# The order of the small products in the cross-attention step of a one-core fused block

### Which function is being tuned?

```python
x = x + cross(layernorm(x), ctx)   # per sequence, 16 heads of 8:
#   score = q @ k.T / dk           # no softmax, so with G = ctx.T @ ctx
#   o = score @ v                  #   k.T @ v = Wk @ G @ Wv.T + biases
x = x + self_attention(layernorm(x))   # q + u_bias against k, q + v_bias against positions
x = x + experts(layernorm(x))
```

### What was edited?

In TensorE's cross step r, t and the sum of values (vs) come directly behind the q and k products, and m, v, positions and c stand together at the end, in this order. v writes a part of the second Gram bank while cross steps run (the old place after that), so that the next step's second Gram half waits for the copy of v. VectorE masks m between the second and third of four bias additions, copies v later, and adds ct last.

```diff
+        v_mid_ps_t = gram_bank[1][:, 2 * GW:2 * GW + P]
@@ VectorE, cross
-                if on(3):
-                    dve.wait_ge(m_ps, i - 2)
-                    dve.tensor_tensor(m_sb...)
                 if on(4):
                     ... yn
-                if on(7):
-                    dve.wait_ge(v_ps, i - 6)
-                    dve.tensor_copy(v_all..., v_ps_t)
                 if on(2):
                     dve.wait_ge(t_ps, i - 1)
-                    for b in range(BT): ... t_sb
+                    for b in range(2):
+                        add_value_bias(slot, b)
+                if on(3):
+                    dve.wait_ge(m_ps, i - 2)
+                    dve.tensor_tensor(m_sb...)
+                if on(2):
+                    for b in range(2, BT):
+                        add_value_bias(slot, b)
                     ... vs_sb
+                    ... rv_sb
+                if on(7):
+                    dve.wait_ge(v_ps, i - 6)
+                    dve.tensor_copy(v_all..., v_mid_ps_t if i - 7 + 5 < MERGE else v_ps_t)
                 if on(3):
                     ... ct_sb
-                if on(2):
-                    ... rv_sb
@@ TensorE, cross
                 if on(0):
+                    if on(6):
+                        pe.wait_ge(v_done, j - 5)
                     gram(1)
                     ... qt
                 if on(5):
                     ... q, k
-                if on(5):
-                    ... v, after y_done, ct_done, v_done
+                if on(0):
+                    pe.wait_ge(qt_done, j + 1)
+                    ... r, t, vs
                 if on(1):
                     ... m, after y_done, ct_done, t_done
-                if on(0):
-                    pe.wait_ge(qt_done, j + 1)
-                    ... r, t, vs
+                if on(5):
+                    if j < MERGE:
+                        v_to = v_mid_ps_t
+                    else:
+                        v_to = v_ps_t
+                        pe.wait_ge(y_done, TILES)
+                        pe.wait_ge(ct_done, TILES)
+                    ... v into v_to, after v_done
+                if on(POS_AT) and j < MERGE:
+                    positions(j - POS_AT)
                 if on(1):
                     pe.wait_ge(m_done, j)
-                    if on(5):
-                        pe.wait_ge(v_done, j - 4)
                     ... c
-                if on(POS_AT) and j < MERGE:
-                    positions(j - POS_AT)
@@ TensorE, attend, first step
+                        pe.wait_ge(v_done, TILES - 4)
```

More of the change, by code:

```diff
@@ L649, in mask_poison, with add_value_bias @@
                 dve.tensor_tensor(abo_row[:], bank[6][:, P:2 * P], ROW("abo"), ALU.add).then_inc(abo_set, 1)
+            def add_value_bias(slot, b):
+                dve.scalar_tensor_tensor(t_sb[:, slot, b, :], ROW("xbv"), g_sb[:, slot, b, D:GW],
+                                         t_bank[:, b * D:(b + 1) * D], ALU.mult, ALU.add).then_inc(t_done, 1)
             def cross(i, slot, on):
@@ L708, in cross @@
                     dve.tensor_scalar(ven[:, slot:slot + 1], mvn[:, slot, 1:2], 1.0, EPS, ALU.mult, ALU.add).then_inc(ven_done, 1)
-                if on(3):
-                    dve.wait_ge(m_ps, i - 2)
-                    dve.tensor_tensor(m_sb[:, other, :, :], m_ps_t.rearrange("p (b n) -> p b n", b=BT),
-                                      W("blk32").unsqueeze(1).broadcast_to([P, BT, 32]), ALU.mult).then_inc(m_done, 1)
                 if on(4):
@@ L717, in cross @@
                     dve.tensor_scalar(yn[:, slot, :], y_sb[:, slot, :], mvn[:, slot, 0:1], rsn[:, slot:slot + 1], ALU.subtract, ALU.mult).then_inc(yn_done, 1)
-                if on(7):
-                    dve.wait_ge(v_ps, i - 6)
-                    dve.tensor_copy(v_all[:, i - 7].rearrange("p b g n -> p (b g n)"), v_ps_t).then_inc(v_done, 1)
                 if is_step(i, 2):
@@ L724, in cross @@
                     dve.wait_ge(t_ps, i - 1)
-                    for b in range(BT):
-                        dve.scalar_tensor_tensor(t_sb[:, slot, b, :], ROW("xbv"), g_sb[:, slot, b, D:GW],
-                                                 t_bank[:, b * D:(b + 1) * D], ALU.mult, ALU.add).then_inc(t_done, 1)
+                    for b in range(2):
+                        add_value_bias(slot, b)
+                if on(3):
+                    dve.wait_ge(m_ps, i - 2)
+                    dve.tensor_tensor(m_sb[:, other, :, :], m_ps_t.rearrange("p (b n) -> p b n", b=BT),
+                                      W("blk32").unsqueeze(1).broadcast_to([P, BT, 32]), ALU.mult).then_inc(m_done, 1)
+                if on(2):
+                    for b in range(2, BT):
+                        add_value_bias(slot, b)
                     dve.wait_ge(vs_ps, i - 1)
                     dve.tensor_scalar(vs_sb[:, slot, :], vs_ps_t, xbv_n, None, ALU.add).then_inc(vs_done, 1)
+                    dve.wait_ge(vs_done, i - 1)
+                    dve.wait_ge(r_ps, i - 1)
+                    dve.tensor_tensor(rv_sb[:, slot, :].rearrange("p (b s) -> p b s", b=BT), r_ps_t.rearrange("p (b s) -> p b s", b=BT),
+                                      vs_sb[:, slot, :].unsqueeze(2).broadcast_to([P, BT, S]), ALU.mult).then_inc(rv_done, 1)
+                if on(7):
+                    dve.wait_ge(v_ps, i - 6)
+                    dve.tensor_copy(v_all[:, i - 7].rearrange("p b g n -> p (b g n)"),
+                                    v_mid_ps_t if i - 7 + 5 < MERGE else v_ps_t).then_inc(v_done, 1)
                 if on(3):
@@ L910, in cross @@
                     mm(k_ps_t, W("awk"), xnt[:, other, :], start=True, stop=True).then_inc(qk_ps, 1)
-                if on(5):
[L912 to L915, removed]
-                    for b in range(BT):
[L917 to L920, removed]
+                if on(0):
+                    pe.wait_ge(qt_done, j + 1)
+                    if on(1):
+                        pe.wait_ge(rv_done, j)
+                    mm(r_ps_t, bk_heads[:], qt[:, slot, :], start=True, stop=True).then_inc(r_ps, 1)
+                    if on(1):
+                        pe.wait_ge(t_done, BT * j)
+                    for b in range(BT):
+                        if b % 2 == 0:
+                            pe.wait_ge(g_done, 2 * j + 1 + b // 2)
+                        last = mm(t_bank[:, b * D:(b + 1) * D], g_sb[:, slot, b, 0:D], W("xwv"), start=True, stop=True)
+                    last.then_inc(t_ps, 1)
+                    mm(vs_ps_t, W("xwv"), g_sb[:, slot, :, D], start=True, stop=True).then_inc(vs_ps, 1)
                 if on(1):
@@ L929, in cross @@
                     last.then_inc(m_ps, 1)
-                if on(0):
-                    pe.wait_ge(qt_done, j + 1)
-                    if on(1):
-                        pe.wait_ge(rv_done, j)
-                    mm(r_ps_t, bk_heads[:], qt[:, slot, :], start=True, stop=True).then_inc(r_ps, 1)
-                    for b in range(BT):
[L936 to L940, removed]
+                if on(5):
[5 more added lines that the diff above has]
+                        pe.wait_ge(ct_done, TILES)
+                    if on(6):
+                        pe.wait_ge(v_done, j - 5)
+                    for b in range(BT):
+                        for h in range(HG):
+                            last = mm(v_to[32 * h:32 * h + 32, 32 * b:32 * b + 32], xnt[:, other, S * b:S * b + S],
+                                      W("awv")[:, 32 * h:32 * h + 32], start=True, stop=True)
+                    last.then_inc(v_ps, 1)
+                if on(POS_AT) and j < MERGE:
+                    positions(j - POS_AT)
                 if on(1):
                     pe.wait_ge(m_done, j)
-                    if on(5):
-                        pe.wait_ge(v_done, j - 4)
                     pe.nop(nofuse=True)
```

### Where does the old version spend its time?

One profiled execution on the slowest core, in us unless ns is written; L12 is line 12 of the kernel. 1 busy time (PEld: TensorE's weight loads), 2 busy tenths in 40 slices (PEclk: granted clock), 3 DMA queues, 4 the chain that ended last, 5 costly groups with the idle time before them and its releaser, 6 DMA issues.

```text
span 465.3 us, 18885 instructions
## 1 busy us (share of the span) xinstructions
PE 434.3 (93%) x7202; PEld 339.0 (73%) x7202; DVE 352.5 (76%) x1457; ACT 218.9 (47%) x613; POOL 245.2 (53%) x465
## 2 busy tenths in 40 slices
PE   6999999999999999998788988887799999999996
PEld 6988999988888888885445556655377677777775
DVE  6777777776677667766546678774699999999994
ACT  1123444444554445443557777675244444444442
POOL 6746666656655565554646477772234444333341
PEclk8899999999999999998769999998699999999999
DMA  4886333355434568442336563200000000000000
GB/s 150 246 224 186 98 97 97 96 139 151 114 115 150 160 186 239 129 138 53 103 101 176 154 179 107 83 4 3 0 14 17 19 18 18 12 19 18 20 18 23
DMA packets 50410, 45.09 MB, mean 97 GB/s; under 512 B 3793, under 2 KB 42385, under 8 KB 50193
## 3 DMA queue, kind: packets, MB, share of 16 engines
q1 hardware_dynamic: 49920, 43.79, 32.8%
q10 hardware_dynamic: 400, 0.10, 0.1%
HBM read 31.19 MB, written 10.58 MB: 90 GB/s over the span
## 4 chain that ended last, share of the span: by engine, by line
PE 88%; issue 3%; DVE 3%; ACT 2%; DMA 2%; POOL 1%; SPq 1%; ACTq 0%; DVEq 0%; POOLq 0%
PE psum L1065 8%; PE psum L868 7%; PE psum L1054 6%; PE psum L1055 6%; PE psum L869 6%; PE psum L938 6%; PE psum L969 4%; PE psum L990 4%; PE psum L1009 4%; PE psum L1043 3%; PE psum L1051 3%; PE psum L1015 3%; PE psum L934 3%; PE psum L918 3%; PE psum L1025 3%
## 5 line engine op out<-in xcount | busy, mean ns | idle before, releaser
L482 POOL TENSOR_TENSOR arena<-arena,half 128x1 f32<-128x1 f32 x32 | 17.5, 548 | 84.0 <-DVE arena L832 84.0
L868 PE MATMUL psum<-arena 128*128 128x129 f32 x256 | 53.1, 289 | 0.1
L726 DVE SCALAR_TENSOR_TENSOR arena<-row_sb,arena,psum 128x128 f32<-128x128 f32 x128 | 36.8, 382 | 17.0 <-PE psum L938 16.9
L869 PE MATMUL psum<-arena 128*128 128x129 f32 x256 | 49.5, 274 | 0.0
L474 POOL TENSOR_TENSOR arena<-arena 128x512 f32<-128x512 f32 x32 | 33.5, 1047 | 27.6 <-issue 14.7
L426 POOL TENSOR_TENSOR arena<-arena,half 128x1 f32<-128x1 f32 x32 | 17.5, 548 | 52.1 <-DVE arena L685 52.1
L505 ACT ACTIVATE pos_st<-psum 128x512 f32<-128x512 f32 x32 | 19.1, 597 | 52.8 <-PE psum L969 52.7
L1065 PE MATMUL psum<-w_sb,arena 128*128 128x128 f32 x320 | 41.1, 275 | 1.7 <-ACT arena L585 1.7
L868 PEld LDWEIGHTS psum<-arena 128*128 128x128 f32 x256 | 40.4, 198 | 1.1 <-DMA arena<-piece_scratch 0.3
L1065 PEld LDWEIGHTS psum<-w_sb,arena 128*128 128x128 f32 x320 | 38.4, 192 | 3.2 <-ACT arena L585 2.2
L869 PEld LDWEIGHTS psum<-arena 128*128 128x128 f32 x256 | 38.9, 192 | 0.0
(11 more groups left out here) (149 smaller groups left out, 1243.7 us busy)
## 6 DMA issues: line engine op xcount, KB each, us to landing
arena<-in_ctx_main SPq DMA_DIRECT2D x32, 512.0 KB
pos_scratch<-pos_st SPq DMA_DIRECT2D x32, 256.0 KB, 3.0
pos_sb<-pos_scratch SPq DMA_DIRECT2D x64, 128.0 KB, 3.0
k_blk<-k_all SPq DMA_DIRECT2D x64, 32.0 KB
out_x<-x_all SPq DMA_DIRECT2D x32, 64.0 KB, 1.5
pos_sb<-in_mask SPq DMA_DIRECT2D x1, 1028.0 KB, 5.1
arena<-piece_scratch SPq DMA_DIRECT2D x64, 9.1 KB
w_sb<-in_weights SPq DMA_DIRECT2D x1, 964.0 KB, 6.3
```

The lines of the kernel that those rows point to most:

```text
L726: dve.scalar_tensor_tensor(t_sb[:, slot, b, :], ROW("xbv"), g_sb[:, slot, b, D:GW], t_bank[:, b * D:(b + 1) * D], ALU.mult, ALU.add).then_ ...
L868: mm(o, c_sb[:, slot, b, 0, 0:D], c_sb[:, slot, b, 0, :], start=True, stop=False)
L869: mm(o, c_sb[:, slot, b, 1, 0:D], c_sb[:, slot, b, 1, :], start=False, stop=False)
```

### How fast was the old version?

| | |
|---|---|
| time, median of 3 runs | 465.98 us |
| time of the profiled execution | 467.07 us |
| its span | 465.3 us |
| TensorE busy | 434.3 us (93%) |
| VectorE busy | 352.5 us (76%) |
| ScalarE busy | 218.9 us (47%) |
| mean granted TensorE clock | 0.963 |
| TensorE in the chain that ended last | 88% |

### Did it help?

| | before | after |
|---|---|---|
| median | 466.76 us (4 runs, 464.51 to 469.78) | 477.0 us (4 runs, 471.78 to 478.32) |
| time of the profiled execution | 467.07 us | 478.32 us |
| its span | 465.3 us | 476.5 us |
| TensorE busy | 434.3 us (93%) | 436.0 us (91%) |
| VectorE busy | 352.5 us (76%) | 356.2 us (75%) |

What follows compares the result with a forecast made beforehand. TensorE was taken to bound the cross stage. Waits of +1.6, +1.6 and +0.8 us less 1.9 us kept by steady steps gave about +2 us; forecast 467.5 us, range 461 to 472.

Steps and rivals of the forecast that it cites:

- The mechanism of that wait: In TensorE's cross step, r waits for ScalarE's qt copy, starting at about 158.44, not 158.21, with t about 0.33 behind.
- the balance of the full step: TensorE's work from 158.21 comes to 0.23 + 0.33 + 0.52 = 1.08 us, as before; the gain is all but eaten.
- a gain of 0.1 us each: Some steady steps on TensorE keep about 0.1 us of the removed tile change, 19 x 0.1 = 1.9 us.
- the price of steps 5 to 12: Without positions TensorE gets to c at 0.76 us and waits about 0.2 a step, 8 x 0.2 = 1.6 us.
- c's wait: VectorE's four bias products take 1.12 us, so m's mask starts some 0.56 us behind t, and c waits for it.
- Steps 1 to 4: Without v, c waits about 0.4 us a step (1.6 us), and r's uncovered wait adds another 0.2 each (0.8 us).
- What changed from full to narrow tiles and back: One change to narrow tiles and back removed per TensorE step: about 0.35 us, at most 31 x 0.35 = 11 us.

### Why was the prediction wrong?

The measured outcome: 2.2% slower (95% interval 1.8 to 2.6%), 477.0 us against 466.76. The forecast was no change that matters, 467.5 us, with a range up to 472. Below, a full step is one of the cross steps 13 to 31, which have all products; steps 5 to 12 have no positions, steps 1 to 4 no q, k and v of the self attention either. The main cause is the wait of r for ScalarE's copy of qt: with qt computed between the two sequences of the second Gram half and copied before that half is, and nothing else of the changed kernel touched, the time was 465.28 us, level with before (ratio 0.9986), while the same edit on the kernel before moved nothing (0.9989).

- **The mechanism of that wait was right, and so was its size.** The prediction had r start 0.23 us late, because ScalarE's copy of qt ends late, and t 0.33 behind it. Measured: r starts 0.46 us behind k instead of 0.22, and t 0.32 behind r. With the wait gone both distances are 0.22, so it takes 0.34 us from every step from 5 on (6.65 to 6.31, 6.34 to 6.00).
- **The step that failed first is the balance of the full step.** The prediction added up r's wait, r, v and m behind k to 1.08 us, exactly the time from k to t before. It took v at 0.28 us, its size in front of m on the same tiles. v now stands in front of the positions, which run on 64-row tiles, and takes 0.41; the same sum comes to 0.24 + 0.32 + 0.41 + 0.24 = 1.21 us. The sum of the forecast then still gave steady steps a gain of 0.1 us each (19 x 0.1 = 1.9 us), for which it had no row, as its own balance was zero. In place of that gain each lost 0.14 us (17 x 0.14 = 2.4 us from step 14 to 30).
- **The step that failed next is the price of steps 5 to 12.** The prediction gave them c's wait alone, 8 x 0.2 = 1.6 us, although r's wait and v's dearer end are in them too: k to r costs 0.14 more, v to c 0.42 more, m 0.13 less, which makes 0.43 us a step and 3.4 us in eight. The idle time of c was 0.22 us, as forecast, but it was put down to the bias additions that VectorE does before the mask. With the mask one addition earlier the step stayed at 6.33 us: the mask starts 0.50 us behind m's start either way, since m has not landed sooner.
- **Steps 1 to 4** were forecast at +0.6 us each, 2.4 in all. Steps 2 to 4 took 0.8 each, and so 2.4 in three steps; that the sums agree is luck. The start of step 1 lies anywhere from 17.3 to 20.7 us in the seven traces, and tells nothing.
- **What changed from full to narrow tiles and back** was thought to be worth up to 0.35 us a step. For the passage by itself that held: with v put back between k and r, and qt early, the full step went from 6.31 to 6.65 us. But that experiment adds two changes of tile shape, and the change itself took away only one of five. Before they were full, 128x32, full, 32x32, 64x32, full; after full, 128x32, 64x32, 32x32, full. Free of the wait that is 6.51 - 6.31 = 0.20 us for one change. The Trainium skill, "TensorEngine Tiling (Array Packing)", section "Key Properties", says that changing the tiling mode, not just the tile, drains TensorE. The trace agrees as far as distances can show it: v to m, on tiles of one shape, goes on after 0.28 us, v to the positions after 0.41, v to r after 0.39. By that rule, counted over all shapes and not as narrow against full, the forecast could have seen v's extra 0.13.
- **The pauses** were not forecast: in the trace of the changed kernel three steps took 8.0 to 8.3 us instead of 6.65, 4.6 us in all, of the 11.2 by which its span was longer. In two of them TensorE stood still for 1.30 and 1.48 us where the program waits for nothing, and in the third the clock was lower. They aren't needed for the outcome: a variant of the changed kernel with another place for the mask had none in its trace and still took 473.99 us. Whether the new order makes them more likely stays open; the traces of before and of the old order with qt early have none at those steps, three of the five with the new order or parts of it have steps of 7.6 to 8.3 us there.

The sum over one trace without pauses, that of the changed kernel with the mask moved: it is 9.2 us behind the kernel before at the start of step 31, 2.4 of it in steps 2 to 4, 3.6 in 5 to 13, 2.3 in 14 to 30, the rest before step 2. Against that trace the one with qt early saves 1.4, 3.0 and, without its own pauses of 1.8, 5.7 us in the same stretches: 10 us, a little more than the whole loss of 9.2. In the full steps the wait alone (0.34 us) is larger than the net loss (0.14), since the bundling by itself is a gain there (0.20).

### What carries over to other kernels?

When products are regrouped on the engine that bounds the kernel, look at what the moved ones were covering: here two narrow products hid the 0.4 us copy between qt and r, and bundling, worth 0.2 us a step, opened a wait that costs 0.34. Count changes of tile shape one by one, 64-row against 128-row too, and price a product by what follows it. An earlier producer is worth nothing while its wait is covered (0.9989) and 10 us once it is open.

### What did the runs show of the hardware that was not expected?

- An open wait on TensorE costs more than its idle time: the product behind the waiting one started 0.32 us later instead of 0.22, so that 0.24 us of wait took 0.34 from the step. A product behind a change of tile shape shows the same distance (r to t 0.33 before, 0.32 with v put back in front of r). The load of weights shows the same: it started 0.11 us ahead of r in the plain stream (153.54 against 153.65), but together with r behind the wait (both 156.99), and together with v and with r behind a change of shape (158.31 and 158.96 in the kernel before). The Trainium skill, "TensorE: Matmul & The Clock Gate", section "Step-by-step: what each phase is for", describes that weight loads can be pulled ahead of running matmuls while matmuls stay in order. The trace agrees in the plain stream; that a wait or a change of shape stops this fits the 0.10 us, but no run here tests it.
- One change of tile shape cost 0.10 to 0.13 us at the place itself (k to v 0.32 instead of 0.22, v to the positions 0.41 instead of 0.28, m to r 0.37 instead of 0.24), and the product behind a return to full tiles started another 0.11 late (r to t 0.33 instead of 0.22). Over a whole step one change fewer was worth 0.20 us and two more cost 0.34.
- After 1.48 us without a product the granted clock was 0.54 over the next 3 us, and pairs of passes took 0.43 us instead of 0.22. After the pause of 1.30 us, 8 us earlier, it had stayed at 1.00.
- TensorE stood still for 1.30 and 1.48 us where the program waits for nothing. The profile puts the second down to "issue", the first to a VectorE operation, though the weight load of the product in question had begun 1.38 us before it. The pauses hang on the place in TensorE's own stream: in the changed kernel they come after its 1579th and its 1704th pass. In the two kernels with qt early they come after the 1455th (1.22 and 0.93 us) and the 1579th (0.18 us in both), in one of them also after the 1704th (0.36 us). So they lie 124 or 125 passes apart. In the microsecond in which each pause of the changed kernel begins, the core's DMA engines are busy nearly throughout (317 and 334 GB/s), but the kernel before has such a burst too (334 GB/s, 108 to 109 us) and no pause. That TensorE waited for its own instructions would fit this; no run tests it.
